# Two small copies of a fused two-layer transformer kernel move from VectorE to ScalarE

## The diff under test

`single_values` leaves VectorE and comes to ScalarE. It waits for the same semaphores, moves the same elements and raises the same `vboth_ready`. In the steady round its call stands behind the copy of `av1` to `o_t` and ahead of `root(run, l, 1)`; in the first three closing rounds likewise, behind that copy.

```
-            def single_values(run, l):          # in the vector block
-                dve.wait_ge(v1_ready.sem, v1_ready.at(l))
-                apart(dve)
-                if run.end:
-                    avuse(run, "av1").wait_full(dve)
-                V.tensor_copy(v_both[0:QW, :, :, 0:HD], v_mid[0:QW, :, 0:D].rearrange("p k (s e d) -> p k s e d", e=2, d=HD)[:, :, :, 0, :])
-                V.tensor_copy(v_both[QW:P, :, :, 16:16 + HD], v_mid[QW:P, :, D:D + QW].rearrange("p k (s d) -> p k s d", d=HD)).then_inc(vboth_ready.sem, 1)
...
                 if e:
                     spiked_norm(avuse(run, "avT1"), y1, link[E])
-                if l:
-                    single_values(run, l)
                 if f:
                     window_maxima(run, 2)
...
+            def single_values(run, l):          # in the scalar block
+                act.wait_ge(v1_ready.sem, v1_ready.at(l))
+                apart(act)
+                if run.end:
+                    avuse(run, "av1").wait_full(act)
+                for e, cols in enumerate((v_mid[0:QW, ...even heads], v_mid[QW:P, ...odd heads])):
+                    last = S.activation(v_both[e * QW:(e + 1) * QW, :, :, 16 * e:16 * e + HD], cols, ACT.Copy)
+                last.then_inc(vboth_ready.sem, 1)
...
                 if e:
                     copied(avuse(run, "av1"), o_t[:], avuse(run, "av1").ap.rearrange("p (v t) -> p v t", v=2)[:, :, 0:T])
+                if l:
+                    single_values(run, l)
                 if l:
                     root(run, l, 1)
                     root(run, l, 2)
...
                 copied(avuse(r0, "av1"), o_t[:], ...)     # closing; r1 and r2 alike
+                single_values(r0, r0.last)
                 root(r0, r0.last, 3)
```

More of the change, by code:

```diff
@@ L1216, in closing @@
                 spiked_norm(avuse(r0, "avT1"), y1, k0[E])
-                single_values(r0, r0.last)
                 gate_values(r0, r0.middle, "f1_2", (2, 3), k0[M])
@@ L1257, in closing @@
                 spiked_norm(avuse(r1, "avT1"), y1, k1[E])
-                single_values(r1, r1.last)
                 attention_out(r1, r1.end)
@@ L1280, in closing @@
                 spiked_norm(avuse(r2, "avT1"), y1, k2[E])
-                single_values(r2, r2.last)
                 clamp_cosh(r2, 4)
@@ L1739, in square_log @@
                 S.activation(zs[:, c], zs[:, c], ACT.Square).then_inc(sq_done.sem, 1)
+            def single_values(run, l):
[3 more added lines that the diff above has]
+                    avuse(run, "av1").wait_full(act)
+                for e, cols in enumerate((v_mid[0:QW, :, 0:D].rearrange("p k (s e d) -> p k s e d", e=2, d=HD)[:, :, :, 0, :], v_mid[QW:P, :, D:D + QW].rearrange("p k (s d) -> p k s d", d=HD))):
+                    last = S.activation(v_both[e * QW:(e + 1) * QW, :, :, 16 * e:16 * e + HD], cols, ACT.Copy)
+                last.then_inc(vboth_ready.sem, 1)
             def weights1(run, n):
@@ L1956, in closing @@
                 copied(avuse(r1, "av1"), o_t[:], avuse(r1, "av1").ap.rearrange("p (v t) -> p v t", v=2)[:, :, 0:T])
+                single_values(r1, r1.last)
                 operands1(r1, r1.middle)
@@ L1988, in closing @@
                 copied(avuse(r2, "av1"), o_t[:], avuse(r2, "av1").ap.rearrange("p (v t) -> p v t", v=2)[:, :, 0:T])
+                single_values(r2, r2.last)
                 root(r2, r2.last, 2)
```

## The computation

```
xn = layernorm(x)
x  = x + L0_attn(xn) + L0_ffn(xn)      # windowed attention, 16 heads of 8, and a latent branch, gated
xn = layernorm(x)
x  = x + L1_attn(xn) + L1_ffn(xn)      # hyperbolic attention, ternary feed-forward 128-512-512-512-128
```

```
neg_inner = tq*tk - sq.sk              # "cosh" of the distance, per head
dist   = arccosh(max(neg_inner, 1 + 1e-7))
attn   = softmax(-dist**2 / sqrt(8), causal) * spike_mask
y      = attn @ v
```

## Where the time went without the edit

| | |
|---|---|
| runs | 1990.13, 1998.73, 2000.18 us |
| profiled execution | 1992.87 us, span 1990.1 us |
| TensorE busy | 1738.8 us, 87% of the span |
| VectorE busy | 1621.5 us, 81% |
| ScalarE busy | 1537.8 us, 77% |
| GpSimd busy | 1012.7 us, 51% |
| chain that ended last | PE 48%, DVE 28%, issue 10%, ACT 10% |
| mean granted TensorE clock | 0.958 of full speed |

### One profiled run, no edit

One profiled execution on the slowest core, in us unless ns is written; L12 is line 12 of the kernel. 1 busy time (PEld: TensorE's weight loads), 2 busy tenths in 40 slices (PEclk: granted clock), 3 DMA queues, 4 the chain that ended last, 5 costly groups with the idle time before them and its releaser, 6 DMA issues.

```text
span 1990.1 us, 53659 instructions
## 1 busy us (share of the span) xinstructions
PE 1738.8 (87%) x18914; PEld 1346.4 (68%) x18914; DVE 1621.5 (81%) x3565; ACT 1537.8 (77%) x2117; POOL 1012.7 (51%) x1176
## 2 busy tenths in 40 slices
PE   4568898999899899989989998998999899899888
PEld 2346676677677667767766776776777676677667
DVE  7778888888888888888888888888888888888785
ACT  8327787878788787878878778877878787877687
POOL 5336554456654445665544565544556554455432
PEclk9779999999999999999999999999999999999899
DMA  7333133323223332322333232233223133323110
GB/s 210 113 88 85 51 92 89 84 59 85 79 58 88 88 84 61 84 80 58 88 88 85 60 83 66 69 88 90 69 69 90 56 80 88 84 54 89 46 46 7
DMA packets 302218, 155.77 MB, mean 78 GB/s; under 512 B 14644, under 2 KB 298196, under 8 KB 302036
## 3 DMA queue, kind: packets, MB, share of 16 engines
q1 hardware_dynamic: 302164, 155.06, 28.9%
HBM read 83.18 MB, written 71.30 MB: 78 GB/s over the span
## 4 chain that ended last, share of the span: by engine, by line
PE 48%; DVE 28%; issue 10%; ACT 10%; SPq 1%; POOL 1%; DVEq 1%; DMA 0%; ACTq 0%; POOLq 0%
PE pu L2322 16%; PE pav L2164 3%; DVE nmax L786 3%; PE pav L2138 3%; PE pav L2162 2%; PE pm L2304 2%; PE pu L2123 2%; DVE zc L979 2%; PE pm L2191 2%; DVE hid L1000 2%; DVE hid L993 2%; ACT L1835 2%; DVE poly L941 1%; DVE u_qk L919 1%; DVE v_both L1018 1%
## 5 line engine op out<-in xcount | busy, mean ns | idle before, releaser
L1424 POOL TENSOR_TENSOR zs<-zc,zs 128x1024 f32<-128x1024 f32 x160 | 376.3, 2361 | 142.0 <-ACT zc L1713 142.0
L2322 PE MATMUL pu<-hid,h1t 128*128 128x256 f32 x1024 | 257.9, 396 | 1.2 <-DVE nmax L786 1.2
L2322 PE MATMUL pu<-hid,h2t 128*128 128x256 f32 x1024 | 240.4, 383 | 4.1 <-DVE hid L1000 4.1
L1402 POOL TENSOR_TENSOR emb<-xn,w_sur 128x256 f32<-128x256 f32 x32 | 23.3, 727 | 381.6 <-PE pm L2191 381.6
L2322 PEld LDWEIGHTS pu<-hid,h1t 128*128 128x128 f32 x1024 | 188.4, 193 | 39.6 <-issue 15.3
L2322 PEld LDWEIGHTS pu<-hid,h2t 128*128 128x128 f32 x1024 | 188.4, 192 | 27.0 <-issue 4.7
L1712 ACT ACTIVATE zs<-zc,mhalf 128x1024 f32<-128x1024 f32 x160 | 182.3, 1139 | 0.6 <-DVE zc L979 0.2
L1713 ACT ACTIVATE zc<-zc,phalf 128x1024 f32<-128x1024 f32 x160 | 181.7, 1136 | 0.0
L773 DVE TENSOR_REDUCE zmin<-pu 128x8 f32<-128x1024 f32 (+2 forms) x123 | 150.0, 1220 | 30.0 <-DVE hid L1000 17.0
L1733 ACT ACTIVATE zs<-zs 128x1024 f32<-128x1024 f32 x160 | 166.9, 1047 | 0.0
L979 DVE TENSOR_SCALAR zc<-pu 128x1024 f32<-128x1024 f32 x123 | 149.1, 1212 | 0.0
(11 more groups left out here) (351 smaller groups left out, 4918.2 us busy)
## 6 DMA issues: line engine op xcount, KB each, us to landing
scr<-parts SPq DMA_DIRECT2D x256, 192.0 KB, 2.1
q_st<-scr SPq DMA_DIRECT2D x128, 256.0 KB, 3.8
scr<-parts SPq DMA_DIRECT2D x128, 128.0 KB, 2.1
k_st<-scr SPq DMA_DIRECT2D x64, 256.0 KB
k_st<-scr SPq DMA_DIRECT2D x32, 512.0 KB, 4.9
x<-in_L_attn_x SPq DMA_DIRECT2D x32, 128.0 KB, 2.9
out<-xold SPq DMA_DIRECT2D x32, 128.0 KB, 1.8
q_st<-m_t SPq DMA_DIRECT2D x128, 4.0 KB
```

Of the source, the lines that this page charges most:

```text
L1424: G.tensor_tensor(zs[:, c], zc[:, c], zs[:, c], ALU.add).then_inc(sum_done.sem, 1)
L2322: last = PE.matmul(u.ap[:, c * T:(c + 1) * T], w[:, k, c * P:(c + 1) * P], src[:, k, :], start=(k == 0), stop=(k == HC - 1))
```

## Timing with the edit

New time over old: 0.987, so faster.

| | before | after |
|---|---|---|
| median (lowest to highest) | 1996.28 us (1990.13 to 2000.18), 4 runs | 1968.95 us (1964.91 to 1976.04), 4 runs |
| profiled execution, span | 1992.87, 1990.1 us | 1964.91, 1963.2 us |
| VectorE, ScalarE busy | 1621.5, 1537.8 us | 1597.2, 1557.2 us |
| 27 rounds, L851 to L851 | 1577.15 us | 1555.6 us |
| from the last of these L851 to the end | 283.5 us | 278.4 us |

The ratio is 0.987, 95% interval 0.9828 to 0.9911. A second measurement on another chip gave 1972.34 us against 2001.01, 0.9858 (0.9822 to 0.9895). The forecast was 1966, with 1954 to 1986 as its range. Of the 42 executions of the kernel before in all measurements, one took 4175.63 us, on the chip of the second four experiments, and the ratios leave it out.

A forecast was written before the change was run, and what follows sets the result against it. VectorE copies held by GpSimd's sum were taken to bound the kernel. Steady rounds 27.1 plus closing rounds 2.6 gave 29.7 us off: 1963 from the profiled execution, 1969 from the median, forecast 1966, range 1954 to 1986.

The forecast's parts named there:

- What bounds the kernel: VectorE's copies L1018 and L1019, caught for about 2 us by GpSimd's sum of unit 1; no engine is full.
- The rival that the stall was hidden: Something as long hides VectorE's stall: 1992 to 2003 us, no change; 13% together with clock lost in some rounds.
- What is late next: On VectorE, L806 waits for unit 1's sum, ending 0.28 us behind it; L966 starts 0.34 us behind the sum.
- ScalarE's copies: Two Copy activations ahead of unit 1's roots, 0.22 us start to start, 0.44 us together, delaying rounds without long copies 0.28 us.
- the rival of dear copies: The two ScalarE copies take 0.80 us, unit 1's sum comes 0.64 us late: 1974 us, from the median 1979; 19%.
- The bounds said for the rounds: Sign in the profile after: all rounds between 57.0 and 57.8 us, where they took 56.9 to 60.7.
- The steady rounds: 27 rounds: 10 with long L1018 gain 2.2 us, 3 gain 3.0, 14 lose 0.28; net gain 27.1 us.
- the third kind: Steady rounds where L1018 slips through and L1019 is caught; 3.0 us gain each from VectorE and TensorE's clock.
- The closing rounds: First gains 3.5 us as TensorE's 4.10 us idle shrinks, second and third lose 0.44 each; net gain 2.6 us.
- The clock: Rival: TensorE idles 0.8 us before the output projection; losing clock every round costs 46 us: 2009, from the median 2015; 8%.
- The offset: Median runs lie 5.9 us above the profiled one, perhaps through two or three more caught copies, and would gain more.

The follow-up runs named there:

- the second four experiments: Four follow-up versions measured on one chip, where the kernel before had a median of 1993.11 us.
- the doubled copies: Changed kernel with the two ScalarE copies made twice, first into a tile nobody reads, ahead of unit 1's roots: 1985.7 us, ratio 0.9968.
- the second execution: The changed kernel measured once more, unaltered, beside the kernel before on another chip: 1972.34 us, ratio 0.9858.

## Looking back

### Why the prediction was right, and what was off

*What bounds the kernel.* Right. The hold of the earlier trace rows is the cost: in reduction form the copies are never held, and the time falls by 1.6%. The rival that the stall was hidden falls with the rounds: in two executions only one has more than 58.3 us, an early one of 60.6.

*What is late next.* Right in kind: L806, ending 0.27 us behind the sum's end (0.28 said). This is where the Trainium skill's rule on two SBUF inputs (page "SBUF — State Buffer", section "Who interferes with whom") decided: L806 has two, and takes more than 0.6 us in 28 of 32 sequences.

*ScalarE's copies.* This is the step that was mis-sized. Said: 0.22 us from start to start, 0.44 for both. Measured: 0.30 us each without overlap, 0.61 for both, and the root behind them starts 0.03 us later still. The 0.16 us between two small activations in the earlier trace rows did not carry over. The measured 0.61 lies about midway between the forecast's 0.44 and the 0.80 of the rival of dear copies. The estimate from the Trainium skill's page "VectorE: DVE Perf Modes", section on the SBUF-source erratum (0.29 us each, 0.59 without overlap), was the nearer one. So sum and clamp come 0.17 us later in every round than the forecast has it, and L806 took over 1.6 us in 17 of 32 sequences, where 0.7 and 1.3 were said. By the doubled copies a round at full clock feels 0.61 of the 0.64 us that ScalarE is delayed, so this is 27 x 0.17 x 0.95 = 4.4 us. The bounds said for the rounds, 57.0 to 57.8 us, were missed by it too: they take 56.7 to 58.3, ten of them 57.8 to 57.9.

*The steady rounds.* Said: 27.1 us. Of the ten long L1018 the last, at 1736.35, lies behind the 27 rounds that are measured here, so 9 x 2.2 + 3 x 3.0 - 15 x 0.28 = 24.6 us were due between the two L851, and 21.5 were measured (19.8 in the second execution). The 4.4 us above are the size of the gap (3.1 and 4.8 us). By kind, against the mean round of 57.61 after: the nine lost 1.9 us of 59.5, the three 3.1 of 60.7, the fifteen grew by 0.3 from their mean of 57.3. The 3.0 us taken for a round of the third kind stood; how they divide between VectorE and TensorE's clock was not measured.

*The closing rounds.* Said: 2.6 us, and with the tenth long copy, and 0.3 us because 15 losing rounds are counted above and 14 were in the forecast, 2.6 + 2.2 + 0.3 = 5.1. Measured 5.1 in the first execution (283.5 - 278.4), 1.6 in the second (281.9). The agreement with the first is partly chance. TensorE's idle of 4.10 us is 0.47 and the feed takes 1.91 us, and the stretch between the last two L851, where this lies, is 5.3 and 3.4 us shorter in the two executions (73.5 us before) where 3.5 were said. But from the last L851 to the end it takes 1.9 and 3.5 us longer (95.1 before) where 0.9 were said. A term of this size can't be checked in single executions.

*The clock.* TensorE stands idle for 1.1 to 1.2 us ahead of the output projection in 16 of the 27 rounds, more than the 0.8 that the rival had, and its next feed takes the 1.99 us of full clock:

```profile
337.50 1.99 PE L2323 MATMUL pu<-hid,h1t 128*128 128x256 f32 x8
```

So the rival's condition came true and its price did not, in any of these rounds. From the second round on the clock of after falls only 20.5 to 22.7 us behind L851, beside two idles of TensorE of 0.66 and 1.1 us, and there it fell before the change too; the projection comes at 34.9 us. But the margin was small: with the copies made twice, an idle of 1.78 us was followed by a fall once in 24 rounds, at the rival's price.

*The offset.* The median fell by 27.3 us, the profiled execution by 28.0. That runs above the profiled one would gain more was not seen.

### What to carry to other kernels

When the time of one and the same instruction has two levels, look on the other engines for what runs beside the long ones; here it was GpSimd's sum. First ask which form of it is not held (here a reduction over an axis of length one), then where in the queue it is free; changing the engine is only one of the ways. When a stall goes, look for the next instruction of the same kind behind it: here L806 stood at the same sum, and its wait was room for 0.96 us of other work. What was moved to ScalarE was paid nearly in full where a sum waited for ScalarE's queue, and cost about 0.14 us a round behind the last roots. And compare rounds at the same clock: the sums of 27 rounds hid that 0.14.

### What the hardware showed

- Two Copy activations of 64 x 128 from SBUF on ScalarE start 0.31 us apart with no overlap; two of 128 x 64 start 0.16 us apart. 1024-column roots start 1.04 us apart at a length of 1.14.
- On VectorE, reductions and copies from the same tile to the same tile behave unlike: 0.27 to 0.28 us always, against 0.2 to 2.3 us.
- GpSimd's own sum keeps its time whether or not VectorE stands behind it: 2.34 to 2.38 us in all 160 cases before the change.
- TensorE kept its full clock over the idle of 1.15 us ahead of the projection, and over one of 1.79 us in 23 of 24 rounds. It fell once behind an idle of 1.78 us, and behind each of the three idles of 2.2 to 2.3 us before the change (the earlier trace rows has one).
